# Two cross-attention layers: reordering a first maximum, an eighth score pair and three roundings

**Profile.** The page is one execution under the profiler, slowest core; times in us unless marked ns, Lnnn a source line. Parts: engine busy times, 40 slices in busy tenths (PEclk is TensorE's granted clock), DMA queues, the critical chain, the costliest instruction groups (busy, mean ns, idle before and its releaser), DMA issues.

```text
span 574.1 us, 7015 instructions
## 1 busy us (share of the span) xinstructions
PE 510.6 (89%) x2288; PEld 333.4 (58%) x2288; DVE 321.9 (56%) x395; ACT 326.3 (57%) x479; POOL 197.4 (34%) x161
## 2 busy tenths in 40 slices
PE   2987779686899999999999999999999998868997
PEld 1644644342476657666676567665766584524776
DVE  2522564629771977187827872797369734864320
ACT  1236235272788368835883588448854785326571
POOL 5320200042056214641363337511833162003753
PEclk9999688697999999999999999999999998978999
DMA  9770051506040615051405250423024220140010
GB/s 271 223 178 0 1 114 50 126 1 148 1 111 3 162 39 124 4 148 38 111 2 113 85 115 11 93 92 89 23 55 107 63 51 1 38 110 1 1 38 37
DMA packets 38528, 42.75 MB, mean 74 GB/s; under 512 B 17763, under 2 KB 21349, under 8 KB 38502
## 3 DMA queue, kind: packets, MB, share of 16 engines
q1 hardware_dynamic: 36244, 41.89, 28.6%
q10 hardware_dynamic: 2258, 0.54, 0.4%
HBM read 11.74 MB, written 5.24 MB: 30 GB/s over the span
## 4 chain that ended last, share of the span: by engine, by line
PE 39%; issue 25%; POOL 15%; DVE 8%; ACT 7%; SPq 3%; DMA 3%; ACTq 0%; POOLq 0%; DVEq 0%
POOL h_lo L1357 6%; PE psP L457 3%; PE psS L610 3%; PE psP L459 3%; PE psP L458 3%; PE psA L464 3%; PE psA L465 2%; PE psA L466 2%; PE psS L581 2%; PE psF L626 2%; PE psP L626 2%; PE psF L629 2%; SPq L352 2%; POOL x_lo L1295 2%; POOL zsum L1346 2%
## 5 line engine op out<-in xcount | busy, mean ns | idle before, releaser
L1357 POOL TENSOR_TENSOR h_lo<-h_f,h_hi 128x512 fp32r<-128x512 f32 x64 | 86.8, 1369 | 165.1 <-ACT h_hi L924 164.8
L943 ACT ACTIVATE probs<-psS 128x512 f32<-128x512 f32 x128 | 72.2, 595 | 39.8 <-PE psS L614 16.1
L1153 DVE TENSOR_REDUCE mx<-psS 128x8 f32<-128x512 f32 x128 | 81.8, 681 | 22.7 <-PE psS L581 11.7
L1161 DVE TENSOR_TENSOR rden<-psP,rinv 128x512 f32<-128x512 f32 x16 | 11.1, 692 | 106.8 <-ACT rinv L959 106.8
L581 PE MATMUL psS<-kb_hi,q_hi 128*128 128x512 f32 x128 | 58.2, 488 | 7.2 <-DVE mx L1153 6.0
L610 PE MATMUL psS<-qs,ks 128*128 128x512 f32 x128 | 55.7, 450 | 8.4 <-DMA qs<-nmx 5.0
L457 PE MATMUL psP<-n_hi,w_hi 128*128 128x512 f32 x128 | 52.3, 409 | 1.5 <-DVE n_lo L1183 1.1
L922 ACT ACTIVATE h_f<-psP,b1f 128x512 f32<-128x512 f32 x64 | 43.9, 686 | 13.1 <-PE psP L459 7.9
L459 PE MATMUL psP<-n_hi,w_lo 128*128 128x512 f32 x128 | 50.1, 392 | 0.0
L458 PE MATMUL psP<-n_lo,w_hi 128*128 128x512 f32 x128 | 50.0, 391 | 0.0
L610 PEld LDWEIGHTS psS<-qs,ks 128*128 128x128 f32 x128 | 25.1, 197 | 34.4 <-ACT probs L943 14.7
(11 more groups left out here) (154 smaller groups left out, 1120.7 us busy)
## 6 DMA issues: line engine op xcount, KB each, us to landing
qs<-q_hi SPq DMA_DIRECT2D x128, 128.0 KB, 2.3
qs<-q_lo SPq DMA_DIRECT2D x64, 128.0 KB, 2.3
x_raw<-in_xT SPq DMA_DIRECT2D x8, 512.0 KB, 4.1
outT<-res SPq DMA_DIRECT2D x16, 256.0 KB, 2.1
raw_w<-in_w1T SPq DMA_DIRECT2D x1, 1024.0 KB, 9.5
raw_w<-in_w2T SPq DMA_DIRECT2D x1, 1024.0 KB, 11.0
ks<-kt_hi_scratch SPq DMA_DIRECT2D x32, 32.0 KB, 1.9
raw_wk<-in_wkT SPq DMA_DIRECT2D x2, 256.0 KB, 4.7
```

The source lines that it names most:

```text
L943: act.activation(probs[:, p % NPB, :], psS[:, p % 2, :], ACT.Exp, scale=SCALE).then_inc(pr_ready[l], 1)
L1153: dve.tensor_reduce(mx[l][:, i, c * HC:(c + 1) * HC], psS[:, c, :].rearrange("p (h k) -> p h k", k=KEYS), AXX, ALU.max).then_inc(mx_ready[ ...
L1357: pool.tensor_tensor(h_lo[:, g, :], h_f[:, g % NHF, :], f(h_hi[:, g, :]), ALU.subtract).then_inc(h_lo_ready, 1)
```

**Timings so far.**

- median of three runs: 577.39 us (576.84 to 578.3)
- profiled execution, its time and its span: 576.2 us, 574.1 us
- busy: PE, DVE, ACT, POOL: 510.6, 321.9, 326.3, 197.4 us
- PE busy from 290 to 360 us: 68.55 of 70 us, granted clock 1.00
- granted clock from 60.0 to 75.7 us: 0.61, with 57 matmuls, 14.83 us busy
- starts of layer 0's reciprocal ahead of the first maximum (six steps): 133.37, 191.64, 251.64, 310.03, 370.02, 428.42 us
- last matmul into the first score bank in the first of these steps: 135.44 us

**Computes.**

```python
def layer0(q, k, v, mask, Wq, bq, Wk, bk, Wv, bv, Wo, bo, gamma, beta):
    query, key, value = (split_heads(a @ W.T + b) for a, W, b in ((q, Wq, bq), (k, Wk, bk), (v, Wv, bv)))
    score = einsum('bhqd,bhkd->bhqk', query, key) / 4
    attn = softmax(where(mask, -inf, score), axis=-1)
    ctx = merge_heads(einsum('bhqk,bhkd->bhqd', attn, value))
    x = q + ctx @ Wo.T + bo
    mu, var = mean(x), mean((x - mean(x)) ** 2)
    return (x - mu) / sqrt(var + 1e-5) * gamma + beta

def layer1(q, k, Wq, bq, Wk, bk, Wv, bv, W1, b1, W2, b2, ln_g, ln_b):
    # the same attention with a causal mask (1024 x 64), without an output projection
    att = layer_norm(merge_heads(att) + q, ln_g, ln_b)
    return gelu(att @ W1.T + b1) @ W2.T + b2 + att      # 256 -> 1024 -> 256
```

**Patch.** Four moves in the engines' queues; no operation is added or removed.

- VectorE: in steps with `ty` and `tv`, the first maximum of layer 0 comes ahead of the reciprocal of layer 0's deviation instead of behind it.
- TensorE: the eighth pair of layer 0 comes right behind the seventh; the query half product that stood between them is done behind the eighth.
- ScalarE and VectorE: the rounding of layer 1's normalised tile (`normal_hi(1, tv)`) comes before the reciprocals of the first half of the heads (behind the sixth exponential, not the seventh), and its low part (`normal_lo(1, tv)`) ahead of that half's normalisation.
- ScalarE, first step only: the attention is rounded (`att_hi`) ahead of the feed-forward weights, not behind them.

```diff
@@ TensorE, attention()
                 scores_pair(l, t, 6)
-                if woven:
-                    q1_half(ty, 1, 0, tx)
                 if l == 1 and tn is not None:
                     q0_half(tn, 0, 0)
                 scores_pair(l, t, 7)
                 if woven:
-                    q1_half(ty, 1, 1, tx)
+                    q1(ty, 1, tx)
@@ ScalarE
-            def weights_1():
+            def weights_q1():
                 ...
+            def weights_1():
+
                 act.wait_ge(loaded["w1"], 16)
@@ ScalarE, step()
                     exponential(0, tx, p, tx)
+                    if p == PPC + 1 and tv is not None:
+                        normal_hi(1, tv)
                     if p == PPC + 1:
                         reciprocals(0, tx, 0, tx)
                     if p == PPC and ty is not None and tv is None:
                         normal_hi(0, ty)
-                    if p == PAIRS - 2 and tv is not None:
-                        normal_hi(1, tv)
                 if ty is not None:
                     queries(1, ty)
                 reciprocals(0, tx, 1, tx)
                 if first:
-                    weights_1()
+                    weights_q1()
                 ...
                     if g == 1 and tx is not None:
                         wait(act, att_ready[0], tx.count(KC, KC))
                         act.copy(att_hi[:], att[:]).then_inc(att_hi_ready, 1)
+                if first:
+                    weights_1()
@@ VectorE, step()
                     queries_lo(0, tx)
+                maximum(0, tx, 0)
                 if ty is not None and tv is not None:
                     inverse_deviation(0, ty)
-                maximum(0, tx, 0)
                 if tv is not None:
                     centre_1(tv)
                 maximum(0, tx, 1)
@@
                     normal(1, tv)
+                if tv is not None:
+                    normal_lo(1, tv)
                 normalise(0, tx, (0,))
-                if tv is not None:
-                    normal_lo(1, tv)
```

More of the change, by code:

```diff
@@ L1258, in step @@
                     normal(1, tv)
-                normalise(0, tx, (0,))
                 if tv is not None:
                     normal_lo(1, tv)
+                normalise(0, tx, (0,))
                 if ty is not None:
```

**Predicted.** The matrix engine was taken to set the pace in steady steps, vector delays becoming its waits; 13.3 - 3.9 - 2.6 = 6.8 us, shaded to 6, gave 583.4 us, range 579.0 to 588.0.

**Effect.** Change in run time: +2.0%.

The changed kernel takes 589.1 us (median of six, 587.94 to 589.86), against 577.24 us before: a ratio of 1.0205 with a 95% interval of 1.0184 to 1.0225. It is slower by 11.9 us. The span of the profiled execution grew by 12.6 us, from 574.1 to 586.7 us.

What follows compares the result with a forecast made beforehand.

Steps and rivals of the forecast that it cites:

- VectorE's delay: Layer 0's first maximum before the reciprocal: about 2.1 us later in each of five steps, 2.8 in the third, plus 13.3.
- the clock: Low clock of 0.61 behind the first step's wait: may partly go away, so the sum of 6.8 is shaded to 6.
- the eighth pair and layer 1's rounding: Matrix engine's 0.96 us wait for layer 0's last exponential: filled by query halves, 0.65 us in six steps, minus 3.9.
- the first step's move: Attention rounded 2.4 us earlier, ahead of a 4.89 us matrix wait: minus 2.4, perhaps 3; 2.6 in the sum.
- The way to the other side: Strongest way to not slower: shorter first-step wait keeps full clock through 60 to 75.7 us, 5 us more, leaving 578.9 us.

**Why the forecast of a loss was right in its direction and too small by half.**

**The cause.** Putting layer 0's first maximum ahead of the reciprocal made the loss. With that one move undone and all others kept the kernel took 567.6 us, 1.5% less than the 576.5 us of before beside it; with that move alone in the kernel before it took 591.6 us, 2.7% more. VectorE works its queue in order: the reciprocal (3.34 us) used to run while TensorE was still making the first scores. With the maximum ahead of it the queue stands idle for 1.98 us until those scores exist, and everything behind comes that much later: centring, the second maximum, the squares, GpSimd's sum, the statistic that TensorE needs.

**The step that held: VectorE's delay.** The prediction took 2.1 us of delay in each of five steady steps and 2.8 us in the third step, 13.3 us. Measured without the clock's part, the five stretches from the mean's statistic to the transposed maxima grew from 59.43 to 69.20 us (with TensorE's wait filled by idle matmuls), by 9.8 us or 1.95 us a step, and the third step by 3.0 us (9.53 to 12.51 us between the mean's statistic and layer 1's variance statistic). That is 12.8 us.

**The step that failed: the clock.** The prediction counted only the delay, and thought of the clock as something that a shorter wait in the first step might give back. It left out that the new waits would take it away. In the changed kernel TensorE waits 2.31 us for the second maximum in a steady step; in the step from 318 us on, 0.6 us after it starts again, its matmuls begin to start 0.43 us apart instead of 0.23, the lower of the two levels (1.2 GHz), and the stretch has a granted clock of 0.88 or 0.89 instead of 1.00. TensorE comes to the variance statistic at 330.01 us, although GpSimd's sum for it was done at 328.79 (it began at 326.62 and took 2.17). The five stretches took 74.37 us, and with the wait filled by ten idle matmuls each 69.20 us at full clock: 5.2 us, and the kernel went from 589.1 to 583.2 us while it did more work. In the third step, behind a wait of 4.35 us for the second maximum (1.18 us before), two more stretches grew: the one from layer 1's variance statistic to the transposed maxima by 1.6 us (2.96 to 4.57), and the one from there to the first values by 1.5 us (5.42 to 6.93), at a granted clock of 0.50 from 141 to 149 us, where both ran at 1.00 before. The 1.6 us also came with the maximum put back (4.57 us at 0.51, in the slowest execution of that kernel), so they are not shown to be the move's, and why the clock was low there stays open. In sum the clock cost 6.7 us, or 8.3 us with these 1.6, and the forecast had it at nothing.

The Trainium skill, page "TensorE: Matmul & The Clock Gate", section "HAM oscillation — how this bites in real kernels", tells of a kernel in which a wait of about 3 to 5 us for a transfer came back in every turn of a loop, throttled TensorE each time, and left the work behind it to start at the low level. The traces agree in the changed kernel, five steps of five, with a shorter wait, and only in part with the maximum moved alone: two steps of five, behind the same wait of 2.31 us.

**The gains were undersized too.** For the eighth pair and layer 1's rounding the prediction took 0.65 us in six steps, 3.9 us. The time from the first to the second half of the products of exponentials and values fell by 0.83 to 0.94 us, 5.3 us in all. The whole wait for the last exponential went (0.95 us): in the steady step that exponential ends at 342.78 us, while TensorE is in the query products until 342.87 us. How much of it is the pair's place and how much the rounding's was not tried. For the first step it took 2.4 to 3 us. In the trace the stretch from the second half of the values to the next variance statistic fell by 3.4 us (26.07 to 22.65): 2.4 us since the rounding no longer waits for the weights, and 1.2 us since the subtraction behind it took 1.23 us instead of 2.43. Before, that subtraction began at 58.03 us, beside one of GpSimd that was already running; now it begins first, at 57.48 us, and GpSimd's rounding, 0.25 us behind it, is the one that is stretched, first before and then after:

```profile
55.91 1.04 POOL L1288 TENSOR_SCALAR x_hi<-x_raw 128x1024 fp32r<-128x1024 f32 x1 [17.33 <-PE psA L565]
57.04 2.34 POOL L1295 TENSOR_TENSOR x_lo<-x_raw,x_hi 128x1024 fp32r<-128x1024 f32 x1
```

```profile
57.73 1.89 POOL L1291 TENSOR_SCALAR x_hi<-x_raw 128x1024 fp32r<-128x1024 f32 x1 [18.07 <-PE psA L565]
```

The Trainium skill, page "SBUF — State Buffer", section "SBUF: two separate sides", says that VectorE, when it reads two SBUF inputs, and GpSimd, when it reads SBUF, share a port pair, which the one that starts first holds for its whole instruction; the trace agrees, with 2.43 us for the subtraction begun behind GpSimd's and 1.23 us for the one begun ahead of it.

Tried alone, the first step's move took the kernel to 574.6 us, a ratio of 0.9973 (0.9947 to 0.9999): 1.9 us by the medians, less than the trace's 3.4 us.

**The way to the other side came in part and was lost again.** The strongest way to a time that is not slower was a clock kept at full behind the first step's shorter wait. It was kept for the twelve matmuls right behind it: they took 2.80 us (58.85 to 61.65) at a granted clock of 1.00, where they had taken 5.14 us at 0.51. But the query product that follows came no sooner by it. From the last of the twelve to that product it now took 6.57 us instead of 4.10, since it waits for VectorE, 1.82 us instead of 0.26: two subtractions of weights that took 0.86 us together when GpSimd stood idle take 3.60 us beside its rounding and subtraction, and the last one takes 3.35 us instead of 2.28, beside GpSimd's sum. The query product itself ran at 0.50 as before (5.29 and 5.28 us). So what the clock gave back, 2.3 us, was gone before the next statistic: from the start of the twelve to it, the first step took 14.66 us, and 14.52 us before.

**The sum.** The forecast was 13.3 - 3.9 - 2.6 = 6.8 us, shaded to 6. The traces have 12.8 + 8.3 - 5.3 - 3.4 = 12.4 us, against 11.9 us between the medians and 12.6 us between the spans; the start of the profiled execution, 1.8 us longer, and a stretch near its end, 1.5 us shorter, nearly cancel. The missed clock is up to 8.3 us of the difference, and the larger gains take 2.2 us back. The prediction's 578.9 us for the case of a clock kept at full, worth 5 us, is a slip of the sum: 577.4 + 6.8 - 5 is 579.2 us, 0.31% above the kernel before.

**What to carry to other kernels.**

In a queue that runs in order, an operation that must wait for another engine belongs behind those whose inputs are already there: ask of each move when its input comes, not only who needs its output. A new wait of TensorE in a stretch that ran at full clock can have two prices, the wait and the slower matmuls behind it; here the second was half of the first. Where moves of one change gain and lose, undo the suspect alone: three of these four moves were worth 1.5%, and the fourth hid it. And follow a gain to the next wait: in the first step VectorE's queue took back what the clock had given.

**What the runs showed of the hardware that was not expected.**

- A single wait of 2.31 us, in a step in which TensorE is otherwise busy, was enough to bring the granted clock down: in all five steady steps of the changed kernel, and in two of five with the maximum moved alone. What decides between these two is not seen in the traces.
- Idle matmuls in the wait made the kernel faster: 50 more of them, 5.9 us less by the medians, 4.8 us by the ratios.
- Behind a wait of 1.31 us in the first step the granted clock stayed at 1.00 for the next 2.80 us; behind one of 4.89 us at the same place it was 0.51, in one trace each.
